# Written-out edge passes, and one gathered column of every third chunk fetched by SyncE in one-row transfers, in a two-layer graph network kernel

### Which function is being tuned?

```python
def _egnn_conv(x, src, dst, edge_attr, W_msg, W_edge, W_root, b):
    msg = x[src] @ W_msg + edge_attr @ W_edge
    agg = jax.ops.segment_max(msg, dst, num_segments=x.shape[0])
    agg = jnp.where(jnp.isneginf(agg), 0.0, agg)
    return agg + x @ W_root + b
...
h = jnp.maximum(_layernorm(x, axis=-1), 0.0)
c1 = leaky_relu(_egnn_conv(h, src, dst, edge_attr, W1_msg, W1_edge, W1_root, b1))
c2 = leaky_relu(_egnn_conv(c1, src, dst, edge_attr, W2_msg, W2_edge, W2_root, b2))
return x + c2
```

### What was edited?

The passes over the chunks, loops or half-loops before, are written out for all engines, so that each chunk has its own split. `picked` columns are split anew between VectorE (144 picks of a chunk in layer 0, 208 in layer 1) and ScalarE (the rest). ScalarE loads 16 addresses at once after its first two loads of 8. The penalties of a chunk are copied by a DMA of SyncE and no longer by ScalarE. Of every third chunk from 5 on, one column (the one after the POOL's) is fetched by SyncE: 128 DMAs of one row of 384 bytes, each at an address read from a register, in parts of 40, 40 and 48 in three successive chunks. TensorE adds that column with one more product by the identity. POOL's columns by chunk are 22, 22, 21 (layer 0), and 22, 21, 21, 21, 21, 21 (layer 1), with chunk 2 at 22. The semaphore increments `apart` ahead of the chunks are left out on SyncE, POOL, ScalarE and in VectorE's step.

```diff
-POOL_COLUMNS = [[22, 22, 22], [22, 21, 22]]
-ACT_FROM = [[272, 272, 272], [320, 192, 320]]
+LAST = CHUNKS - 1
+BARE = 2
+POOL_COLUMNS = [[22, 22, 21], [22, 21, 21, 21, 21, 21]]
+DVE_ROWS = [144, 208]
+LIFTED_FROM, LIFTED_EACH = 5, 3
...
-LOADED = 8
+LOADED, ACT_LOADED = 8, 16
+LIFT_PARTS, LIFT_PARTS_LAST = [0, 40, 80, P], LIFTED_EACH - 1
...
+def long_batches(first, last):
+    return batches(first, first + ACT_LOADED) + [(at, ACT_LOADED) for at in range(first + ACT_LOADED, last, ACT_LOADED)]
...
             def __init__(s, name, layer):
-                s.tg = POOL_COLUMNS[layer]
-                s.act_from = ACT_FROM[layer]
-                s.dve_from = [(tg - FROM) * P for tg in s.tg]
+                shares = POOL_COLUMNS[layer]
+                s.lifts = {k: n for n, k in enumerate(range(LIFTED_FROM, CHUNKS - BARE, LIFTED_EACH))}
+                s.tg = [shares[k % len(shares)] + (shares[k % len(shares)] < 22 and k % LIFTED_EACH == 2 and k not in s.lifts)
+                        for k in range(CHUNKS - BARE)] + [T] * BARE
+                s.picks_from = [tg + (k in s.lifts) for k, tg in enumerate(s.tg)]
+                s.dve_from = [(first - FROM) * P for first in s.picks_from]
+                s.act_from = [first + DVE_ROWS[layer] for first in s.dve_from]
...
+            def pen_loads(ph, k):
+                wait_slot(sp, ph.columns, T * (k - RING + 1))
+                sp.dma_start(pen[:, k % RING, :], penalty[:, T * k:T * (k + 1)]).then_inc(ph.pen_loaded[k % RING], 16)
...
+            def lift(ph, table, k, part):
+                n = ph.lifts[k]
+                if part == 0:
+                    sp.wait_ge(ph.lift_ids_loaded[n % 2], 16 * (n // 2 + 1))
+                    wait_slot(sp, ph.msg_ready, NQ * (k - 2 * LIFTED_EACH + 1) if n > 1 else 0)
+                for at in range(LIFT_PARTS[part], LIFT_PARTS[part + 1], LOADED):
+                    sp.load(lift_registers, lift_ids[0:1, n % 2, at:at + LOADED])
+                    for p in range(at, at + LOADED):
+                        node = sp.snap(lift_registers[p - at], min_val=0, max_val=N - 1)
+                        sp.dma_start(lift_rows[p:p + 1, n % 2, :], table[bass.ds(node, 1), :]
+                                     ).then_inc(ph.lifted[n % 2], 16)
+                if part == LIFT_PARTS_LAST and k + LIFTED_EACH in ph.lifts:
+                    lift_ids_load(ph, k + LIFTED_EACH)
...
-                with sp.Fori(1, FULL) as i:
-                    step(i, RING)
+                for k in range(RING, CHUNKS):
+                    ids_loads(ph, k)
+                    for part in range(LIFTED_EACH):
+                        if k + 1 - part in ph.lifts:
+                            lift(ph, table, k + 1 - part, part)
+                    attr_loads(ph, k)
+                    edge_store(ph, k - RING)
+                    pen_loads(ph, k)
...
-                with pool.Fori(1, FULL) as i:
-                    step(i)
-                step(FULL, LEFT, last=True)
+                for k in range(CHUNKS):
+                    c = k % RING
+                    pool.wait_ge(ph.ids_loaded[c], 16 * (k // RING + 1))
+                    wait_slot(pool, ph.msg_ready, NQ * (k - RING + 1))
+                    for t in range(ph.tg[k]):
+                        pool.indirect_dma_start(
...
+                        for u in range(max(t, tg), t + n):
+                            if u < ph.picks_from[k]:
+                                b = ph.lifts[k] % 2
+                                pe.wait_ge(ph.lifted[b], 16 * P * (ph.lifts[k] // 2 + 1))
+                                mm = pe.matmul(to[:, (u - t) * D:(u - t + 1) * D], ident[:, :], lift_rows[:, b, :],
+                                               start=False, stop=(u == t + n - 1))
+                                continue
...
-                        act.copy(pen[:, c, :], penalty[:, bass.ds(T * k, T)]).then_inc(ph.pen_ready, 1)
-                            parts = batches(ph.act_from[c], PICKS * P)
+                        parts = long_batches(ph.act_from[k], PICKS * P)
```

More of the change, by code:

```diff
@@ L91, in batches @@
 def batches(first, last):
-    return range(first, last, LOADED)
+    return [(at, LOADED) for at in range(first, last, LOADED)]
+def long_batches(first, last):
+    return batches(first, first + ACT_LOADED) + [(at, ACT_LOADED) for at in range(first + ACT_LOADED, last, ACT_LOADED)]
 def slots_of(parts, t):
@@ L110 @@
 assert NP * NODES == N and NG * GT == NODES and sum(TP_BANKS) == GT and NR % 2 == 0 and NSTEPS * NR == NG
-assert P * EPP == E and CHUNKS * T == EPP and LEFT > 0 and len(BANK_OF) == NQ and T % 4 == 1
-assert P % LOADED == 0 and all(a % LOADED == 0 for a in sum(ACT_FROM, []))
+assert P * EPP == E and CHUNKS * T == EPP and len(BANK_OF) == NQ and T % 4 == 1
+assert P % ACT_LOADED == 0 and all(n % ACT_LOADED == 0 for n in DVE_ROWS)
 def build(nc, x, src, dst, edge_attr, w_msg, w_edge, w_root, bias, out):
@@ L178, in build @@
         pick_t = sb("pick_t", [D, RING, PICKS * P])
+        lift_ids = sb("lift_ids", [1, 2, P], I32)
+        lift_rows = sb("lift_rows", [P, 2, D])
         end_ids = sb("end_ids", [P, NR, GT], I32)
@@ L243, in __init__ @@
             def __init__(s, name, layer):
-                s.tg = POOL_COLUMNS[layer]
-                s.act_from = ACT_FROM[layer]
-                s.dve_from = [(tg - FROM) * P for tg in s.tg]
-                assert all(first < last for first, last in zip(s.dve_from, s.act_from))
+                shares = POOL_COLUMNS[layer]
[5 more added lines that the diff above has]
+                s.act_from = [first + DVE_ROWS[layer] for first in s.dve_from]
+                s.lifted, s.lift_ids_loaded = sems(name + "_lifted", 2), sems(name + "_lift_ids_loaded", 2)
                 s.attr_loaded, s.ids_loaded = sems(name + "_attr_loaded", RING), sems(name + "_ids_loaded", RING)
@@ L269, in build, with addresses @@
         serial = itertools.count()
-        def addresses(engine, c, at):
-            registers = [engine.alloc_register(f"address{next(serial)}") for _ in range(LOADED)]
-            engine.load(registers, picks[0:1, c, at:at + LOADED])
+        def addresses(engine, c, at, size):
+            registers = [engine.alloc_register(f"address{next(serial)}") for _ in range(size)]
+            engine.load(registers, picks[0:1, c, at:at + size])
             return [engine.snap(r, donate=True, min_val=feat_at, max_val=feat_at + 4 * (N - 1),
@@ L285, in copies, with gathered_by, gathers @@
             return ins
-        def gathered_by(ph, last, c, t):
-            return ph.last_gathered[t // 4] if last and c == LAST else ph.gathered[c]
+        def gathered_by(ph, k, t):
+            return ph.last_gathered[t // 4] if k == LAST else ph.gathered[k % RING]
+        def gathers(ph, k):
+            return 16 * sum(ph.tg[j] for j in range(k % RING, k + 1, RING))
         def store_msg_rows(engine, ph, layer, it, b):
@@ L322, in norm_loads, with ids_loads @@
                     load_x(x_in[:, b, :], it, b)
-            def ids_loads(ph, i, c, picked=True):
-                k = RING * i + c
-                wait_slot(sp, ph.gathered[c], 16 * ph.tg[c] * i)
+            def ids_loads(ph, k):
+                c = k % RING
+                wait_slot(sp, ph.gathered[c], gathers(ph, k - RING) if k >= RING else 0)
                 sp.dma_start(ids[:, c, :], src_chunks[:, k, :]).then_inc(ph.ids_loaded[c], 16)
-                if not picked:
+                if ph.tg[k] == T:
                     return
@@ L344, in edge_store @@
-            def edge_store(ph, i, c, first=0, last=T):
-                sp.wait_ge(ph.columns, T * (RING * i + c) + last)
-                sp.dma_start(run_chunks[:, RING * i + c, first * D:last * D], run[:, c, first * D:last * D]
-                             ).then_inc(ph.stored[c], 16)
[L349 to L356, removed]
-                with sp.Fori(1, FULL) as i:
-                    step(i, RING)
-                step(FULL, LEFT, last=True)
[L361 to L367, removed]
+                                 pick_table[:, PICKS * k:PICKS * (k + 1)].rearrange("p t -> t p")).then_inc(ph.picks_loaded[c], 16)
@@ new lines, in attr_loads, with edge_store @@
+            def attr_loads(ph, k):
+                wait_slot(sp, ph.turned, 2 * (k - RING + 1))
+                sp.dma_start(attr[:, k % RING, :], attr_chunks[:, k, :]).then_inc(ph.attr_loaded[k % RING], 16)
+            def pen_loads(ph, k):
+                wait_slot(sp, ph.columns, T * (k - RING + 1))
+                sp.dma_start(pen[:, k % RING, :], penalty[:, T * k:T * (k + 1)]).then_inc(ph.pen_loaded[k % RING], 16)
+            def edge_store(ph, k, first=0, last=T):
+                c = k % RING
+                sp.wait_ge(ph.columns, T * k + last)
+                sp.dma_start(run_chunks[:, k, first * D:last * D], run[:, c, first * D:last * D]
+                             ).then_inc(ph.stored[c], 16)
@@ new lines, in _, with lift_ids_load @@
```

(215 more changed lines are left out.)

14 lines of the change are left out of this document (4 added, 10 removed).

### What did one profiled run look like?

The page is one execution under the profiler, slowest core; times in us unless marked ns, Lnnn a source line. Parts: engine busy times, 40 slices in busy tenths (PEclk is TensorE's granted clock), DMA queues, the critical chain, the costliest instruction groups (busy, mean ns, idle before and its releaser), DMA issues. The chain is left out here.

```text
span 7240.1 us, 165804 instructions
## 1 busy us (share of the span) xinstructions
PE 4017.1 (55%) x13948; PEld 2687.8 (37%) x13948; DVE 5390.4 (74%) x48924; ACT 6003.5 (83%) x59526; POOL 5402.2 (75%) x5725
## 2 busy tenths in 40 slices
PE   5666566566656656656654455445445445545544
PEld 4444444444434444444542232223233223333323
DVE  6888888888888888888447777777777777777763
ACT  5999888888888888888268888888888888888860
POOL 5777777777777777777677777777777777777776
PEclk9666666666666666666656666666666666666665
DMA  3333333333333333333323333333333333333333
GB/s 109 98 105 105 104 95 104 101 98 104 95 104 98 101 104 96 105 97 103 89 75 105 100 100 105 102 98 105 105 95 105 105 97 103 105 100 100 105 100 101
DMA packets 433872, 728.68 MB, mean 101 GB/s; under 512 B 264944, under 2 KB 277828, under 8 KB 400884
## 3 DMA queue, kind: packets, MB, share of 16 engines
q1 hardware_dynamic: 241528, 423.22, 18.3%
q0 software_dynamic: 181600, 279.30, 17.7%
q10 hardware_dynamic: 9756, 17.95, 0.8%
HBM read 397.99 MB, written 322.05 MB: 99 GB/s over the span
## 5 line engine op out<-in xcount | busy, mean ns | idle before, releaser
L441 POOL DMA_INDIRECT rows<-msg_table,ids x5471 | 5174.2, 946 | 1695.9 <-issue 1680.5
L284 ACT COPY pick_t<-feat_t 96x1 f32 x58384 | 5659.1, 187 | 583.6 <-issue 564.4
L284 DVE COPY pick_t<-feat_t 96x1 f32 x41328 | 2981.9, 141 | 818.9 <-issue 459.0
L600 PE MATMUL bank<-w_blocks,attr_t 128*128 128x384 f32 (+1 forms) x3500 | 1827.8, 613 | 3033.0 <-DMA rows<-msg_table,ids 1631.9
L1055 DVE SCALAR_TENSOR_TENSOR run<-run,pen,bank 128x96 f32<-128x96 f32 x6250 | 1892.4, 303 | 681.5 <-PE bank L603 629.7
L600 PEld LDWEIGHTS bank<-w_blocks,attr_t 128*128 128x128 f32 (+1 forms) x3500 | 792.0, 250 | 3720.8 <-DVE run L1055 2677.6
L603 PE MATMUL bank<-rows,ident 128*128 128x384 f32 (+1 forms) x3008 | 1410.2, 557 | 0.0
L603 PEld LDWEIGHTS bank<-rows,ident 128*128 128x128 f32 x3008 | 721.8, 240 | 581.0 <-issue 329.6
L1004 DVE TENSOR_TENSOR hot<-iota_bank,node_p 128x1125 bf16<-128x1125 f32 x375 | 462.5, 1233 | 0.2
L1008 DVE TENSOR_TENSOR hot<-iota_bank,node_j 128x900 bf16<-128x900 f32 x375 | 379.8, 1013 | 0.0
L610 PE MATMUL bank<-w_msg,pick_t 96*128 96x96 f32 x1558 | 377.1, 370 | 0.0
(11 more groups left out here) (98 smaller groups left out, 885.0 us busy)
## 6 DMA issues: line engine op xcount, KB each, us to landing
run_rows<-run SPq DMA_DIRECT2D x248, 1200.0 KB
attr<-in_edge_attr SPq DMA_DIRECT2D x250, 400.0 KB
rows<-msg_table,ids POOLq DMA_INDIRECT x5471, 2.5
msg_table<-msg_out ACTq DMA_DIRECT2D x40, 234.4 KB
out<-msg_out ACTq DMA_DIRECT2D x20, 234.4 KB
rows<-in_x SPq DMA_DIRECT2D x20, 210.0 KB
msg_out<-in_x SPq DMA_DIRECT2D x20, 210.0 KB
ids<-in_src SPq DMA_DIRECT2D x250, 12.5 KB
```

Of the source, the lines that this page charges most:

```text
L284: ins = copy(pick_t[:, c, at + n:at + n + 1], feat_bytes[:, bass.ds(address - feat_at, 4)].bitcast(F32))
L441: pool.indirect_dma_start(out=rows[:, c, t * D:(t + 1) * D], out_offset=None, in_=table, in_offset=bass.IndirectOffsetOnAxis(ap=ids[:, c, ...
L600: pe.matmul(to, attr_t[0:n * DE, c, g * P:(g + 1) * P], w_blocks[layer][0:n * DE, 0:n * D], start=True, stop=False)
```

### How long did it take before?

| what | before |
|---|---|
| median of 3 executions | 7241.24 us (7240.81 to 7245.85) |
| the profiled execution's own time | 7242.05 us |
| span of its trace | 7240.1 us |
| busy: POOL | 5402.2 us (75%), 5725 instructions |
| busy: ScalarE (ACT) | 6003.5 us (83%), 59526 instructions |
| busy: VectorE (DVE) | 5390.4 us (74%), 48924 instructions |
| busy: TensorE (PE) | 4017.1 us (55%), 13948 instructions |
| DMA packets | 433872, 728.68 MB, mean 101 GB/s |

### What happened to the run time?

Slower: a run takes 4.0% more time than it did.

The changed kernel takes 7536.18 us (median; 7533.13 to 7541.27) against 7243.55 us for the kernel before in the same measurement: 1.0403 times as long, 95% interval 1.039 to 1.0415. It is 293 us slower, where 7122 us, some 122 us less, was forecast.

What follows compares the result with a forecast made beforehand. The prediction took POOL's gathers to bind both edge passes: 7241 us less 125 us for 100 gathers gives 7116 us, plus a few us for uneven chunks and starts: 7122 us, range 7095 to 7200 us.

Steps and rivals of the forecast that it cites:

- POOL binds, and a gather less is worth 1.253 us: Both edge passes: POOL's gathers bind, and each gather removed saves 1.253 us as long as the other engines keep up.
- the 125 summed: POOL in both layers: 40 gathers fewer in layer 0 and 60 in layer 1, 100 in all, save 125 us.
- ScalarE and VectorE keep up narrowly: Waits for TensorE: ScalarE's 1.0 us a chunk, VectorE's 2.5 us, most of which 16 more layer 1 picks eat.
- Fewer, longer address loads: ScalarE: these and the moved penalty copy should give back about 1 us a chunk.
- The smallest issue shown takes 0.34 us, for 128 pieces; a single row should take less [than the 0.48 us left]: SyncE's one-row transfers: each should issue in less than 0.34 us, within the 0.48 us left for it.
- The budget of 62 us for 128 rows in three chunks: SyncE: of 65.6 us waiting in three chunks, 62 us remain after shorter periods and three penalty loads, 0.48 us a row.
- The other work of SyncE: SyncE beside the one-row transfers: 15 us of old work and 2 us of penalties in three chunks.
- The rival: SyncE: a one-row issue costs 0.69 us, three chunks take 105 us, not 80, about 9150 us; chance of slower 0.22.

### Why was the prediction wrong?

**The main cause.** The changed kernel is 293 us slower because SyncE can't issue its work in the time of a chunk. Three chunks took it 86.5 us, 67.6 us of that for 128 one-row transfers, where POOL needs 80. So its loads came late: between 4200 and 7000 us POOL waited 229.9 us for source ids and TensorE 1004.6 us for edge attributes. Without these transfers, and all else as changed, the kernel took 0.9964 of the time before; with only 64 of 128 rows 0.9853; with all 128 but at fixed addresses 0.9863; and with their addresses loaded 16 at a time instead of 8, 0.9965.

**"POOL binds, and a gather less is worth 1.253 us": right.** In the changed kernel POOL's busy time fell by 94.0 us for the 100 gathers taken out. There its waits for SyncE's loads hid the gain. With SyncE fetching only half the rows, and POOL the same gathers, the kernel took 0.9853 of the time before, 106 us of the 125 summed.

**"ScalarE and VectorE keep up narrowly": nearly right.** With half the rows fetched, VectorE's waits for TensorE between 500 and 7000 us fell from 587.6 to 149.2 us, and POOL waited 35 us for row buffers that TensorE had not freed. That covers the difference between 125 and 106 us. Fewer, longer address loads were to give ScalarE time back; its time between picks rose instead, from 564.4 to 584.5 us. A load of 16 addresses took it 1020 ns in the changed kernel (median of all its loads, most of them of 16), where one of 8 took 543 ns before. Its wait for turned attributes fell from 247.8 to 82.8 us, as the row of that run shows:

```profile
L813 ACT COPY attr_t<-turn_a 128x512 f32<-128x512 f32 x250 | 143.4, 574 | 83.0 <-PE turn_a L623 82.8
```

**"The smallest issue shown takes 0.34 us, for 128 pieces; a single row should take less [than the 0.48 us left]": the step that failed.** The budget of 62 us for 128 rows in three chunks was nearly right, and so was the statement on the issue: the transfer instruction of one row took 0.226 us. But the price of a row is the time from one transfer to the next, and that was 0.525 us. The text took the length of one instruction and left out what stands ahead of it in SyncE's own stream: a load of eight addresses, 785 ns, for every eight rows; 73 ns of register work for each; and the time between instructions. With the load and the register work taken away, by rows at fixed addresses, a row cost 0.33 us. The Trainium skill gives a floor of about 600 ns for a `tensor_load` (DMA: Bandwidth & Descriptors, section "Latency and other measured facts"). This case agrees for SyncE, where the shortest load of eight was 690 ns, but not for ScalarE, where one took 543 ns in the kernel before; there the measurement decides.

The miss in size is larger than 0.525 against 0.48 us, since the 0.525 us leave out the first load ahead of each part. From the issue of `picks` to the first transfer SyncE took 2.71, 2.59 and 2.66 us in the three chunks, and 3.1 us in all three with fixed addresses: 4.8 us less. With 0.6 us for loading the addresses of the next column, the fetched column cost 67.6 + 4.8 + 0.6 = 73 us where 62 were left, 0.57 us a row: 11 us too much in three chunks.

**The other work of SyncE: about right, and by two errors that offset each other.** 15 us of old work and 2 us of penalties were reckoned for three chunks. Beside the transfers the changed kernel has 86.5 - 67.6 = 18.9 us, but 5.4 us of these are the loads for the fetched column just named. The old work and the penalties took 13.5 us, 3.5 less than reckoned. The issue of `ids` took 0.34 us in the kernel before and takes 1.5 to 1.8 us in the changed one; the issue of the edge attributes, which follows the transfers now, takes 0.4 us where it took 2.2 us (median), as in this line of the kernel before (timeline of SyncE):

```profile
5027.85 2.23 SPq L342 DMA_DIRECT2D attr<-in_edge_attr  x1
```

**The rival named the mechanism, with too high a price.** It said that the one-row transfers fill SyncE, put 0.69 us on a row, as from one issue to the next in the trace of before, and came to 9150 us (7122 and 80 times 25 us are 9122 us). The truth lay between its price and the one of the forecast. Only the outcomes at these two ends were worked out. With the 17 us reckoned for other work, POOL's 80 us are full at (80 - 17) / 128 = 0.49 us a row, and just above that point the kernel is slower by some hundreds of us and not by 1900.

**Why the loss is not larger.** Between 500 and 3500 us (layer 0) a chunk took 28.76 us from one `ids` to the next, against 27.39 us before; between 4200 and 7000 us (layer 1) 28.81 against 27.04 us. These 1.37 and 1.77 us over 122 chunks each would be 383 us; the kernel lost 293 us. But POOL issued 81 gathers in each 100 us from 200 to 600 us, as before; in the next two 100 us it issued 77 and 74, where it had been 80 and 81. Row by row of the two kernels, from 300 to 400 and 400 to 500 us (before, then after; the length, busy us and instructions of PE, PEld, DVE, ACT and POOL, granted clock, DMA share, GB/s):

```profile
300.00:400.00 100.00, 65.83 (x253) 44.44 (x251) 87.11 (x681) 92.62 (x940) 75.62 (x81) 0.70 0.40 107
400.00:500.00 100.00, 64.82 (x254) 44.33 (x255) 87.36 (x690) 91.88 (x931) 75.62 (x81) 0.71 0.38 104
```

```profile
300.00:400.00 100.00, 68.74 (x250) 47.16 (x250) 84.18 (x653) 89.39 (x894) 75.62 (x81) 0.64 0.36 92
400.00:500.00 100.00, 60.82 (x240) 42.98 (x241) 81.80 (x658) 87.76 (x883) 75.61 (x81) 0.67 0.41 108
```

VectorE and ScalarE already do less, while POOL still keeps its pace. It loads into three buffers in a ring, so SyncE can fall behind for a while at the start of each pass before POOL feels it. If some 20 chunks of each pass are spared in this way, the other 102 lose 320 us, less some 20 us that the fewer gathers save in the spared ones: 300 us, an estimate from these rows that no run tried.

### What carries over to other kernels?

An engine without a busy row can bind too: before work is moved to a queue that waits, take its wait per period as a budget and hold against it the full time from one issue to the next, with address loads and register work, not the length of the issuing instruction. Where that sum lands near the budget (here 86.5 us against 80) the forecast has two outcomes, and their prices belong in it: here a row at 0.525 us made the kernel 4% slower, at 0.49 us 0.35% faster. When a full queue makes other engines wait, reordering it mostly renames the waits: with the attributes issued ahead of the one-row transfers, 1004.6 us for one load became 744.6 + 287.1 us for two, and the kernel gained 56 of the 293 us. Taking instructions off the queue helped: fetching 16 addresses by one load gained 317 us.

### What did the runs show of the hardware?

- A load of addresses into registers took SyncE 785 ns for 8 and 1253 ns for 16, 1.6 times as long (medians). For eight, ScalarE took 543 ns and VectorE 593 ns in the kernel before, so the same load was dearer on SyncE. ScalarE gained little from a load of 16: 1020 ns (median of its loads in the changed kernel, most of them of 16), 1.9 times as long as one of 8.
- A one-row transfer at a fixed address took SyncE 0.33 us from one to the next, and 10240 of them beside the other traffic did not lengthen POOL's gathers (946 ns each, as before).
- The time of an issue depended on the ones before it: `ids` took 0.34 us in the kernel before, where it followed the store alone, 1.8 us in the changed kernel behind the store and the penalties, and 0.42 us (median) with the penalties copied by ScalarE again. But then the way from `picks` to the first transfer grew by 1.3 us, and SyncE's saving of 0.35 us a chunk was less than the 0.58 us that the penalties' issue seemed to take. The issue of the edge attributes took 2.2 us (median) in the kernel before, behind that of `picks`, and 0.4 us in the changed kernel, behind the one-row transfers.
